# An expert-sorted audio tower: the tile plan in rows instead of tiles

**Profile.** The page is one execution under the profiler, slowest core; times in us unless marked ns, Lnnn a source line. Parts: engine busy times, 40 slices in busy tenths (PEclk is TensorE's granted clock), DMA queues, the critical chain, the costliest instruction groups (busy, mean ns, idle before and its releaser), DMA issues.

```text
span 193.1 us, 5509 instructions
## 1 busy us (share of the span) xinstructions
PE 170.6 (88%) x1942; PEld 143.5 (74%) x1943; DVE 128.6 (67%) x464; ACT 86.8 (45%) x181; POOL 90.0 (47%) x132
## 2 busy tenths in 40 slices
PE   7899988999999999999999998999996889898200
PEld 3459766997997997997996997986755689788200
DVE  0175289569879748739829938768999979786200
ACT  3063474761822822722732731721535488794000
POOL 8234293013147146137128128132168677777780
PEclk9999999999999999999999999999999999999955
DMA  5999999901802911811002002001633677672210
GB/s 154 318 384 381 427 386 285 305 27 25 304 23 75 313 38 55 298 60 55 0 0 82 0 0 82 3 27 58 179 125 98 181 243 216 205 213 89 83 49 0
DMA packets 22555, 28.24 MB, mean 146 GB/s; under 512 B 2239, under 2 KB 20487, under 8 KB 22280
## 3 DMA queue, kind: packets, MB, share of 16 engines
q1 hardware_dynamic: 19896, 21.65, 35.8%
q0 software_dynamic: 2640, 6.34, 8.8%
HBM read 20.59 MB, written 8.31 MB: 150 GB/s over the span
## 4 chain that ended last, share of the span: by engine, by line
PE 61%; DVE 16%; DMA 9%; issue 4%; POOL 3%; SPq 2%; ACT 1%; POOLq 1%; DVEq 0%; ACTq 0%
PE ps L934 37%; PE ps L891 9%; DMA xb<-in_x_dram 3%; PE ps L1116 3%; DMA xb<-sorted_rows 3%; PE ps L972 3%; POOL out_dram L404 3%; DMA out_dram<-xb,token 3%; PE ps L1086 2%; PE ps L990 2%; DVE xb L857 2%; PE ps L868 2%; DVE wproj_lo L818 1%; DVE xT_lo L849 1%; DVE att L596 1%
## 5 line engine op out<-in xcount | busy, mean ns | idle before, releaser
L374 POOL DMA_INDIRECT sorted_rows<-row,pos x24 | 24.8, 1035 | 40.9 <-DVE pos L651 25.3
L404 POOL DMA_INDIRECT out_dram<-xb,token x31 | 30.2, 974 | 9.7 <-issue 6.4
L934 PE MATMUL ps<-wqkg_hi,xT_hi 128*128 128x264 f32 (+1 forms) x96 | 28.6, 298 | 0.4 <-DVE xT_lo L815 0.4
L934 PE MATMUL ps<-wqkg_lo,xT_hi 128*128 128x264 f32 (+1 forms) x96 | 27.1, 282 | 0.0
L934 PE MATMUL ps<-wqkg_hi,xT_lo 128*128 128x264 f32 (+1 forms) x96 | 27.1, 282 | 0.0
L388 POOL TENSOR_TENSOR hb<-h,bias_bc 128x256 f32<-128x256 f32 x24 | 16.9, 740 | 19.7 <-DVE row L616 12.2
L934 PE MATMUL ps<-wexp_hi,xT_hi 128*128 x62 | 20.1, 324 | 2.6 <-DVE xb L857 2.2
L934 PEld LDWEIGHTS ps<-wqkg_hi,xT_hi 128*128 128x128 f32 x96 | 18.1, 188 | 3.0 <-issue 3.0
L545 ACT ACTIVATE sxn<-xb 128x256 f32<-128x256 f32 x31 | 18.4, 595 | 4.0 <-DMA xb<-sorted_rows 3.9
L891 PE MATMUL ps<-xb,filt 128*32 128x256 f32 x320 | 19.5, 382 | 0.6 <-DMA xb<-in_x_dram 0.6
L934 PEld LDWEIGHTS ps<-wqkg_lo,xT_hi 128*128 128x128 f32 x96 | 18.1, 189 | 0.0
(11 more groups left out here) (160 smaller groups left out, 425.0 us busy)
## 6 DMA issues: line engine op xcount, KB each, us to landing
xb<-in_x_dram SPq DMA_DIRECT2D x16, 640.0 KB, 7.0
xb<-sorted_rows SPq DMA_DIRECT2D x31, 129.5 KB, 2.8
xb<-in_x_dram SPq DMA_DIRECT2D x8, 256.0 KB, 4.6
wexp<-in_wexpT_dram SPq DMA_DIRECT2D x2, 1024.0 KB, 10.3
sorted_rows<-zero_row SPq DMA_DIRECT2D x1, 1036.0 KB, 13.2
wqkg<-in_wqkgT_dram SPq DMA_DIRECT2D x2, 388.0 KB, 3.4
out_dram<-xb,token POOLq DMA_INDIRECT x31, 2.9
sorted_rows<-row,pos POOLq DMA_INDIRECT x24
```

Of the source, the lines that this page charges most:

```text
L374: pool.indirect_dma_start(sorted_rows, bass.IndirectOffsetOnAxis(ap=pos[a][:, t:t + 1], axis=0), row[a][:, t, :], None, bounds_check=E * R ...
L404: pool.indirect_dma_start(out_rows, bass.IndirectOffsetOnAxis(ap=token[u][:, 0:1], axis=0), y[u], None, bounds_check=NTOK - 1, oob_is_err= ...
L934: ins = nc.tensor.matmul(o, lhsT[l](k), rhs[r](k), start=i == 0, stop=i == len(terms) - 1)
```

**Old kernel.**

- median of 3 runs: 195.74 us (195.35 to 196.02)
- the profiled execution: its time: 195.36 us
- the profiled execution: its span: 193.1 us
- TensorE matmul busy: 170.6 us (88%)
- VectorE busy: 128.6 us (67%)
- ScalarE busy: 86.8 us (45%)
- GpSimd busy: 90.0 us (47%)

**Task.**

```python
def _L0_ffn_ref(x, gate_w, expert_w):
    scores = jnp.einsum('bsh,eh->bse', x, gate_w)
    chosen = jnp.argmax(scores, axis=-1)
    onehot = jax.nn.one_hot(chosen, gate_w.shape[0], dtype=x.dtype)
    expert_out = jnp.einsum('bsh,efh->bsef', x, expert_w)
    return x + jnp.einsum('bsef,bse->bsf', expert_out, onehot)
...
h = _L0_tok_ref(x, L0_tok_h0)
h = h + _L0_attn_ref(_layernorm(h, axis=-1), L0_attn_qkv_weight, L0_attn_proj_weight, L0_attn_proj_bias)
h = h + _L0_ffn_ref(_layernorm(h, axis=-1), L0_ffn_gate_w, L0_ffn_expert_w)
```

**Modification.** The plan keeps its counts in rows (multiples of 128) instead of in tiles. Rounding to whole tiles is done by adding a constant 1.5 x 2^23 x 128 in the same operation that reads the totals, and the constant is taken away in the next one. First and last rows of the experts lie side by side in `edge_row`, and `jump`, `jumped` and `jumps_to` handle both in one operation. The conversion to integers is the output type of the last operation. The late row offsets are all made ahead of tile 2's work, the skips ahead of tile 3 and the late weight offsets ahead of tile 4, each of which stood one tile later. The early ends have four operations where there were three. TensorE's wait for `plan_step` 2 is as it was.

```diff
-ROUND = 1.5 * 2 ** 23
-HALF = 0.5 - 0.5 / P
+ROUND_ROWS = 1.5 * 2 ** 23 * P
+HALF_ROWS = 0.5 * P - 0.5
...
@@ -667,30 +668,26 @@
 
                 return v.rearrange("p (n a) -> p n a", a=1).to_broadcast([P, n, m])
 
-            def plan_ends(n, begins, half, total, turn):
-
+            def plan_ends(n, shift, from_round, total, turn):
 
                 dve.wait_ge(S["total_done"], turn)
-                link(nc.vector.tensor_scalar_add(last_row[:, :], total, -float(P)))
-                link(nc.vector.tensor_tensor(count[:, :], total, begins, ALU.subtract))
-                link(nc.vector.tensor_scalar(part[:, :], count[:, :], 1.0 / P, half, ALU.mult, ALU.add))
-                link(nc.vector.tensor_scalar(tiles[:, :], part[:, :], ROUND, ROUND, ALU.add, ALU.subtract))
-                link(nc.vector.tensor_tensor(upto[:, :, :], over(tiles[:, :], E, E), const("upto").rearrange("p (e f) -> p e f", f=E), ALU.mult))
-                link(nc.vector.tensor_reduce(ends[:, :], upto[:, :, :], AX_X, ALU.add))
-                nc.vector.tensor_tensor(past[:, 0:n, :], over(ends[:, :], n, E), each(const("tile")[:, 0:n], n, E), ALU.is_le)
-                link(nc.vector.tensor_tensor(starts[:, :], ends[:, :], tiles[:, :], ALU.subtract))
+                link(nc.vector.scalar_tensor_tensor(rounded[:, :], total, shift, from_round, ALU.add, ALU.add))
+                nc.vector.tensor_scalar_add(edge_row[:, 1, :], total, -float(P))
+                link(nc.vector.scalar_tensor_tensor(upto[:, :, :], over(rounded[:, :], E, E), -ROUND_ROWS,
+                                                    const("upto").rearrange("p (e f) -> p e f", f=E), ALU.add, ALU.mult))
+                link(nc.vector.tensor_reduce(bounds[:, 1:], upto[:, :, :], AX_X, ALU.add))
+                nc.vector.tensor_tensor(past[:, 0:n, :], over(bounds[:, 1:], n, E), each(const("rows")[:, 0:n], n, E), ALU.is_le)
 
             def plan_jumps(begins):
 
-
-                link(nc.vector.scalar_tensor_tensor(first_row[:, :], starts[:, :], -float(P), begins, ALU.mult, ALU.add))
-                link(nc.vector.tensor_tensor(first_jump[:, 0:E - 1], first_row[:, 1:], first_row[:, 0:E - 1], ALU.subtract))
-
-            def plan_rows(n):
-
-                link(nc.vector.tensor_tensor(jumped[:, 0:n, :], past[:, 0:n, :], over(first_jump[:, :], n, E), ALU.mult))
-                link(nc.vector.tensor_reduce(row_at[:, 0:n], jumped[:, 0:n, :], AX_X, ALU.add))
-                link(nc.vector.scalar_tensor_tensor(row_at[:, 0:n], row_at[:, 0:n], first_row[:, 0:1], const("rows")[:, 0:n], ALU.add, ALU.add))
+                link(nc.vector.tensor_tensor(edge_row[:, 0, :], begins, bounds[:, 0:E], ALU.subtract))
+                link(nc.vector.tensor_tensor(jump[:, :, 0:E - 1], edge_row[:, :, 1:], edge_row[:, :, 0:E - 1], ALU.subtract))
+
+            def plan_rows(n, edges):
+
+                link(nc.vector.tensor_tensor(jumped[:, 0:edges, 0:n, :], past[:, 0:n, :].rearrange("p (a n) e -> p a n e", a=1).to_broadcast([P, edges, n, E]),
+                                             jump[:, 0:edges, :].rearrange("p d (a e) -> p d a e", a=1).to_broadcast([P, edges, n, E]), ALU.mult))
+                link(nc.vector.tensor_reduce(jumps_to[:, 0:edges, 0:n], jumped[:, 0:edges, 0:n, :], AX_X, ALU.add))
 
             def plan_weights(n, first, turn):
 
@@ -698,30 +695,27 @@
                 nc.vector.tensor_scalar(w_off[:, WLEAD + first:WLEAD + first + n], expert[:, 0:n], float(E - 1), float(C), ALU.min, ALU.mult).then_inc(S["plan_ready"], 1)
 
             def plan_early_offsets():
-                nc.vector.tensor_copy(r_off[:, 0:EARLY], row_at[:, 0:EARLY]).then_inc(S["rows_planned"], 1)
-
-            def plan_early_weights():
-                plan_weights(EARLY, 0, 1)
-
-                link(nc.vector.tensor_scalar_min(starts[:, :], starts[:, :], float(EARLY)))
-                link(nc.vector.scalar_tensor_tensor(tiles[:, :], ends[:, :], float(EARLY), starts[:, :], ALU.min, ALU.subtract))
-                link(nc.vector.scalar_tensor_tensor(begin[:, :], tiles[:, :], float(P), const("base"), ALU.mult, ALU.add))
-
-            def plan_late_ends():
-
-                link(nc.vector.tensor_tensor(last_jump[:, 0:E - 1], last_row[:, 1:], last_row[:, 0:E - 1], ALU.subtract))
-                link(nc.vector.tensor_tensor(last_jumped[:, :, :], past[:, :, :], over(last_jump[:, :], TILES - EARLY, E), ALU.mult))
-                link(nc.vector.tensor_reduce(row_end[:, :], last_jumped[:, :, :], AX_X, ALU.add))
+
+                nc.vector.scalar_tensor_tensor(r_off[:, 0:EARLY], jumps_to[:, 0, 0:EARLY], edge_row[:, 0, 0:1], const("rows")[:, 0:EARLY],
+                                               ALU.add, ALU.add).then_inc(S["rows_planned"], 1)
+
+            def plan_early_ends():
+
+                link(nc.vector.tensor_scalar_min(bounds[:, :], bounds[:, :], float(EARLY * P)))
+                link(nc.vector.tensor_tensor(begin[:, :], bounds[:, 1:], bounds[:, 0:E], ALU.subtract))
+                link(nc.vector.tensor_tensor(begin[:, :], begin[:, :], const("base"), ALU.add))
+                link(nc.vector.tensor_scalar(late_round[:, :], begin[:, :], -1.0, ROUND_ROWS, ALU.mult, ALU.add))
 
             def plan_late_offsets():
 
-                link(nc.vector.scalar_tensor_tensor(row_from[:, :], row_end[:, :], last_row[:, 0:1], row_at[:, :], ALU.add, ALU.min))
-                nc.vector.tensor_copy(r_off[:, EARLY:TILES], row_from[:, :]).then_inc(S["rows_planned"], 1)
+                link(nc.vector.scalar_tensor_tensor(row_at[:, :], jumps_to[:, 0, :], edge_row[:, 0, 0:1], const("rows")[:, 0:TILES - EARLY], ALU.add, ALU.add))
+                nc.vector.scalar_tensor_tensor(r_off[:, EARLY:TILES], jumps_to[:, 1, :], edge_row[:, 1, 0:1], row_at[:, :],
+                                               ALU.add, ALU.min).then_inc(S["rows_planned"], 1)
 
             def plan_late_skips():
 
-
-                link(nc.vector.tensor_tensor(twice[:, :], row_at[:, :], row_from[:, :], ALU.subtract))
+                dve.wait_ge(S["rows_planned"], 2)
+                link(nc.vector.tensor_tensor(twice[:, :], row_at[:, :], r_off[:, EARLY:TILES], ALU.subtract))
                 link(nc.vector.tensor_scalar(skip[:, EARLY:TILES], twice[:, :], const("lane"), float(BIG), ALU.is_gt, ALU.mult))
 
             def experts_lo(k, part):
@@ -770,7 +764,8 @@
                 if prev and not now:
                     places(s, a, rank_late)
                     second_stats(s - 2, a)
-                    plan_early_weights()
+                    plan_weights(EARLY, 0, 1)
+                    plan_early_ends()
                 if old and prev:
                     second_rstd_shift(s - 2, a)
                 if now and not (isinstance(s, int) and s == 0):
@@ -782,7 +777,7 @@
                 if old and now:
                     places(s, a, rank_early)
                     if not nxt:
-                        plan_ends(EARLY, const("base"), -HALF, total_early, 1)
+                        plan_ends(EARLY, -HALF_ROWS, const("round"), total_early, 1)
                 if isinstance(s, int) and s == 1:
                     experts_lo(0, 1)
                 if now:
@@ -801,7 +796,7 @@
                     experts_lo(1, 1)
                 if old and now and not nxt:
                     plan_jumps(const("base"))
-                    plan_rows(EARLY)
+                    plan_rows(EARLY, 1)
                     plan_early_offsets()
                 if prev:
                     residual(s - 1, n, turn)
@@ -828,20 +823,18 @@
                     second_rstd_shift(s - 2, a)
                     tile(-1, 7, -1)
                     tile(0, 0, 0)
-                    plan_ends(TILES - EARLY, begin[:, :], HALF, total_late, 2)
+                    plan_ends(TILES - EARLY, HALF_ROWS, late_round[:, :], total_late, 2)
                     tile(1, 1, 0)
 
             def tile(j, u, turn):
 
                 if isinstance(j, int) and j == 2:
                     plan_jumps(begin[:, :])
-                    plan_rows(TILES - EARLY)
+                    plan_rows(TILES - EARLY, 2)
+                    plan_late_offsets()
                 if isinstance(j, int) and j == 3:
-                    plan_late_ends()
-                    plan_late_offsets()
+                    plan_late_skips()
                 if isinstance(j, int) and j == 4:
-                    plan_late_skips()
-                if isinstance(j, int) and j == 5:
                     plan_weights(TILES - EARLY, EARLY, 2)
                 if there(j + 2):
                     v = (u + 2) % 4
-        "tile": _np.arange(TILES),
+        "round": ROUND_ROWS - e * REGION - P,
```

(17 more changed lines are left out.)

**Effect.** The edit cost 0.58% of the run time.

The kernel after takes 196.66 us, the median of 20 runs (196.18 to 198.20), beside 195.73 us before (195.28 to 196.22, 20 runs). The ratio is 1.0058 with a 95% interval of 1.0042 to 1.0074: it is slower by about 0.93 us. The forecast was 195.8 us and no change.

A forecast was written before the change was run, and what follows sets the result against it. The prediction took GpSimd's back-to-back output scatters to bound the kernel's end. Later projection 0.15, extra early-ends operation 0.20 and closed hole -0.26 summed to +0.1 us, giving 195.8 us, no change, range 195.1 to 196.4 us.

The forecast's parts named there:

- GpSimd's row of 31 output scatters: End of the kernel: 31 scatters of 0.974 us, 1.29 us per tile, back to back, were said to set the end.
- its first link: The last scatters of sorted rows, starting at 144.88 us before; the time moves with them or with a hole in the row.
- TensorE's projection waits for the second planning step: At 127.78 us before: the second step becomes a 64-wide product behind an unlinked addition, costing 0.15 us, and VectorE waits.
- the strongest way to the other side: VectorE not held by the projection: scatters up to 0.75 us sooner, hole closed, 194.8 us; faster by over 0.3%: chance 0.21.
- One linked operation more in the early ends: Plan of the early ends, on the way to the shift: one more linked operation, costing about 0.2 us.
- The two terms together: Later projection and the extra linked operation: together the scatters were to start 0.35 us later.
- The hole ahead of tile 3's scatter: GpSimd idle 0.56 us before the scatter at 152.83 us; less VectorE work before tile 3 closes it, saving 0.26 us.
- the forecast of +0.1 us: Sum over the whole kernel, 0.15 + 0.20 - 0.26 us: 195.8 us, no change; within 0.3% had chance 0.65.

**Why the prediction was wrong.**

The outcome: the kernel became slower by 0.93 us (ratio 1.0058), where no change was forecast, at 195.8 us. The main cause is outside the plan. Dropping 23 columns from the constants moved the buffers that the rows of the input are loaded into (the x buffers) from a multiple of 256 bytes to 160 bytes past one, and with the queue full (11 to 16 us) the startup loads went from 384 to 350 GB/s. With nothing but 96 unused bytes ahead of those buffers, the changed kernel took 195.96 us, level with before (ratio 0.9991, interval 0.9955 to 1.0027), and 32 unused bytes alone made the old kernel slower, at 196.88 us (ratio 1.0049, 1.0018 to 1.0080).

Step by step:

- *The end is set by GpSimd's row of 31 output scatters, and the time moves only with what moves its first link.* Right. In the changed kernel they run with 0.3 us between them from 150.00 us to the last one at 188.33.
- *So only the plan's operations near 127 to 145 us can move that link* (taken for granted, not said). This is the step that failed. The forecast took the sum of the terms in the touched stretch for the whole sum, and held everything ahead of it fixed. The list of the constants, which lost 23 columns, was read as a change of what is computed, not as a change of where every later buffer lies. In the traces the stretch begins 0.83 us late, and 0.78 of that arose by 31.4 us: the first division of the attention step on VectorE starts at 31.36 and not at 30.58.
- How it comes about: slower x loads let the expert weights land later; GpSimd, idle for 1.05 us until then, runs its two additions of the identity to them at 26.23 to 31.40 instead of 25.19 to 30.03; VectorE can't finish a 16-element operation beside the second one (2.37 us instead of 0.16) and divides late. With the weights' loads issued ahead of those of the third pair of sequences, and every buffer left where the change had put it, the changed kernel took 195.65 us. So it isn't the slow rows themselves that cost the time, but the weights behind them, and it isn't the new address of some other buffer either, as seen by the engines. That the late additions cost it by holding VectorE is read from the traces: no run took the additions off GpSimd.
- *TensorE's projection waits for the second planning step, 0.15 us later.* Right: 0.13 us. It starts 1.10 us after `place`, the operation that adds up the positions ahead of the plan, where it was 0.97. This also settles the strongest way to the other side, that the shorter early plan would reach the scatters: VectorE ends the early offsets sooner and then idles 0.59 us for the projection and 0.47 us for the block products. (That way's own terms, 0.75 and 0.26 us off 195.74, give 194.7 and not 194.8 us, and either lies below the stated range of 195.1 to 196.4 us.)
- *One linked operation more in the early ends, 0.2 us.* Right: from their first operation to the next one behind them the early ends take 0.81 us (139.33 to 140.14) where they took 0.60 (138.39 to 138.99). The two terms together were put at 0.35 us; from `place` to the last group of sorting scatters they came to 0.29 or 0.30 us in five versions of the changed kernel, whatever the buffers' place, and to 0.26 in the sixth.
- *The hole ahead of tile 3's scatter closes, -0.26 us.* Right as a mechanism. But the net is -0.15 us (42.32 us from that group to the last scatter, where it was 42.47), as the last sorting scatter takes 1.13 us and not 0.97. In the changed kernels it runs beside a product of 320 elements that was one of 160; that this is what holds it was not tested.
- The sum of these, +0.15 us, is what the forecast of +0.1 us meant. It is too small for the medians to show: the two changed kernels whose buffers lie on the grid have ratios of 0.9991 and 0.9990, with intervals of a third of a per cent either way. That it is +0.15 rests on the traces alone.

**What to carry to other kernels.**

A change to the width of any buffer moves all those behind it. When a diff adds, drops or narrows one, ask which loads that run against a full queue have their destination behind it, and compare their rate in an early window of both traces before looking at the changed code. Try the buffers that large loads of short rows fill on multiples of 256 bytes, by order or with a pad, so that small edits ahead of them cost nothing. And when two engines slow each other, a load that lands a microsecond later can cost nearly as much at the end, by moving one of the two onto the other's critical operation.

**What the runs showed of the hardware.**

With the queue full (11 to 16 us), loads of rows of 1024 bytes or less into on-chip buffers ran at 383 or 384 GB/s with the x buffers on multiples of 256 bytes, in three traces, and at 350 or 351 GB/s at 32, 128, 160 or 192 bytes past one, in five: 9% less, as much at 32 bytes as at 192. A multiple of 64 or of 128 bytes gave nothing. The traces don't show byte addresses. They are those of the program's allocation, and what the runs by themselves show is that places 256 bytes apart are alike. The buffers behind the x buffers moved with them in every padded run, so that it is the x buffers' address alone is inferred from the load rate.

The Trainium skill ("DMA: Bandwidth & Descriptors", section "How a descriptor splits into AXI transactions") describes transfers cut into pieces of 256 bytes, where a read that starts off a 256-byte boundary costs a further piece. Worked out from that, as an estimate, a 1024-byte row off the grid would have five pieces and not four. Here the written side moved and the loss was 9%, so the runs bear out the grid, not the full cost of a fifth piece.

VectorE operations of 3 and 16 elements took 2.07 and 2.37 us while GpSimd added to 128x1024 elements, and 0.16 us otherwise. An operation with one input from TensorE's result memory was not held: 0.92 us (before) and 0.96 (after) beside an addition, and 0.96 at 43.22 us of before, long after the additions.

The executions also differ by how early the work on the first x rows gets going. In eight traces, one of each kernel, VectorE's first write of the block-diagonal operand (`bd`) came between 25.07 and 26.77 us, both early and late with the buffers on the grid and off it. The unchanged kernel spread from 195.07 to 197.68 us in the later runs. That is wider than the effect studied, which is why the lowest times help: 195.15 to 195.18 us with the changed kernel's buffers on the grid, 196.18 to 196.34 us with them off it.
